# Attention and mixture-of-experts block: earlier token gathers, one shared unit and the shared down products between expert pairs, final sums in PSUM

### What is the reference?

```python
x = layernorm(x + attention(x))          # 2048 rows of 256
logits = x @ gate_w.T                    # 32 experts, the best 3 of 8 groups kept
topk_w, topk_idx = top_k(softmax(masked), 6); topk_w *= 16
# slot = expert*48 + position, tokens past 48 in an expert dropped
buf = zeros(E*C+1, h).at[slot].set(x[tok_idx])
xb = buf[:E*C].reshape(E, C, h)
g, u = split(einsum("ech,ehf->ecf", xb, w_gate_up))      # f = 2*176
yb = einsum("eci,eih->ech", silu(g) * u, w_down)
out = einsum("tk,tkh->th", topk_w, yflat[slot])
gs, us = split(x @ ws_gate_up)                            # 2*352
out = out + silu(gs) * us @ ws_down
return layernorm(x + out)
```

### Which lines change?

Twelve gathers are issued earlier, among the last products of the shared units, and four more behind the second scatter. The twelfth shared unit (number 11) moves behind the gate and up product of pair 1, into PSUM banks 2 and 3. Shared down products 0 to 11 stand one pair later than before; 12 to 15 go straight into the PSUM place of the final sum. The transposes of the third and fourth group of token rows stand behind pairs 2 and 5, not 1 and 4. The final sum of `yacc` and the two tables is made by matmuls with the identity in PSUM; `yacc` is added there ahead of the tables. VectorE takes its statistics and ScalarE its input from PSUM, and the stores are eight of two tiles each, issued by SyncE, in place of sixteen by ScalarE.

```diff
--- before.py
+++ after.py
@@ -111,6 +111,12 @@
 SHARED_FIRST = 5
 SHARED_SECOND = 7
 SHARED_THIRD = 8
+SHARED_FOURTH = 11
+FILL_UP = {0: 11}
+FILL_DOWN = {p: p - 1 for p in range(1, 13)}
+ADDED = len(FILL_DOWN)
+SLOT_TURNS = {2: 2, 5: 3}
+SUM_BANKS = [0, 1, 4, 5, 6, 7, 2, 3]
 
 
 def block_kernel(nc, x, xT_d, wqkv_d, wo_d, qn, kn, cos_d, sin_d, gw_d, wgu_d, wd_d, wsgu_d, wsd_d, out):
@@ -279,7 +285,13 @@
         et_done, et_read = sem("et_done"), sem("et_read")
         ey_done, ey_evac, added = sem("ey_done"), sem("ey_evac"), sem("added")
         acc_in = [sem(f"acc_in{k}") for k in range(NT // 2)]
-        var2, rln2, nmr_done, norm_done, out_done = sem("var2"), sem("rln2"), sem("nmr_done"), sem("norm_done"), sem("out_done")
+        sum_done, var2, rln2, nmr_done, norm_done, out_done = sem("sum_done"), sem("var2"), sem("rln2"), sem("nmr_done"), sem("norm_done"), sem("out_done")
+
+        def sum_place(i):
+            return ps[:, SUM_BANKS[i // 2], D * (i % 2):D * (i % 2) + D]
+
+        def shared_bank(n):
+            return 4 + 2 * (n % 2) if n < SHARED_FOURTH else 2
 
         block = ctx.enter_context(nc.Block())
         x_v = x.rearrange("(i p) d -> p i d", p=P)
@@ -358,7 +370,10 @@
             for k in range(NT // 2):
                 sp.dma_start(accA[:, 2 * k:2 * k + 2, :], accA_v[:, 2 * k:2 * k + 2, :]).then_inc(acc_in[k], 16)
                 sp.dma_start(accB[:, 2 * k:2 * k + 2, :], accB_v[:, 2 * k:2 * k + 2, :]).then_inc(acc_in[k], 16)
-            sp.wait_ge(out_done, 16 * NT)
+            for k in range(NT // 2):
+                sp.wait_ge(norm_done, k + 1)
+                sp.dma_start(out_v[:, 2 * k:2 * k + 2, :], accA[:, 2 * k:2 * k + 2, :]).then_inc(out_done, 16)
+            sp.wait_ge(out_done, 16 * (NT // 2))
 
 
         @block.tensor
@@ -538,10 +553,10 @@
             def shared_up(n):
                 tc, (f0, fn) = n // 3, SFC[n % 3]
                 if n >= 2:
-                    pe.wait_ge(gu_read, n - 1)
+                    pe.wait_ge(gu_read, n - 1 if n < SHARED_FOURTH else n)
                 for u in range(2):
                     for k in range(KC):
-                        last = mm(ps[0:fn, 4 + 2 * (n % 2) + u, :], wsgu[:, k, SI * u + f0:SI * u + f0 + fn],
+                        last = mm(ps[0:fn, shared_bank(n) + u, :], wsgu[:, k, SI * u + f0:SI * u + f0 + fn],
                                   x1T[:, k, 512 * tc:512 * tc + 512], start=k == 0, stop=k == KC - 1)
                 last.then_inc(gu_done, 1)
 
@@ -576,12 +591,16 @@
                 if i % 4 == 0:
                     pe.wait_ge(act_done, 3 * (i // 4) + 3)
                 if i == 0:
-                    pe.wait_ge(slot_done, 1)
-                if i >= 2:
+                    pe.wait_ge(gu_read, SHARED_UNITS)
+                if 2 <= i < ADDED:
                     pe.wait_ge(sd_added, i - 1)
+                place_ = ps[:, 2 + i % 2, 0:D] if i < ADDED else sum_place(i)
                 for c, (f0, fn) in enumerate(SFC):
-                    last = mm(ps[:, 2 + i % 2, 0:D], actS[0:fn, c, P * i:P * i + P], wsd[0:fn, c, :], start=c == 0, stop=c == 2)
+                    last = mm(place_, actS[0:fn, c, P * i:P * i + P], wsd[0:fn, c, :], start=c == 0 and i < ADDED, stop=c == 2 and i < ADDED)
                 last.then_inc(sd_done, 1)
+
+            def add_rows(k, rows, start, stop):
+                return mm(ps[:, SUM_BANKS[k], :], ident[:, :], rows[:, 2 * k:2 * k + 2, :].rearrange("p i d -> p (i d)"), start=start, stop=stop)
 
             for n in range(1, SHARED_FIRST):
                 shared_up(n)
@@ -604,7 +623,7 @@
             for u in range(2):
                 last = mm(ps[:, 3, 0:PAIRS], lists[:, 1 - u:3 - u, :].rearrange("e k c -> e (k c)"), lane[:, u, :], start=u == 0, stop=u == 1)
             last.then_inc(slot_done, 1)
-            for n in range(SHARED_THIRD, SHARED_UNITS):
+            for n in range(SHARED_THIRD, SHARED_FOURTH):
                 shared_up(n)
 
 
@@ -623,7 +642,7 @@
                 pe.wait_ge(ew_in[p % WR], 32 * (p // WR) + 32)
                 pe.wait_ge(xbt_read, KC * (p // 4) + KC)
                 if p == 0:
-                    pe.wait_ge(gu_read, SHARED_UNITS)
+                    pe.wait_ge(gu_read, SHARED_FOURTH)
                 if p >= 2:
                     pe.wait_ge(eact_done, p - 1)
                 for c in range(KC):
@@ -660,12 +679,30 @@
                 if p + 1 < PAIRS:
                     gate_up(p + 1)
                 turn_act(p)
-                if p < NT:
-                    shared_down(p)
+                if p in FILL_UP:
+                    shared_up(FILL_UP[p])
+                if p in FILL_DOWN:
+                    shared_down(FILL_DOWN[p])
                 expert_down(p)
-                if p in (1, 4):
-                    for n in range(2 * KC + KC * (p // 4), 3 * KC + KC * (p // 4)):
-                        slots_turned(n)
+                if p in SLOT_TURNS:
+                    for c in range(KC):
+                        slots_turned(SLOT_TURNS[p] * KC + c)
+
+            pe.wait_ge(sd_added, ADDED)
+            for k in range(ADDED // 2, NT // 2):
+                add_rows(k, yacc, True, False)
+            for i in range(ADDED, NT):
+                shared_down(i)
+            pe.wait_ge(et_read, PAIRS)
+            pe.wait_ge(xbt_read, KC * 4)
+            for k in range(ADDED // 2):
+                if SUM_BANKS[k] == 6:
+                    pe.wait_ge(ey_evac, PAIRS)
+                add_rows(k, yacc, True, False)
+            for k in range(NT // 2):
+                pe.wait_ge(acc_in[k], 32)
+                add_rows(k, accA, False, False)
+                add_rows(k, accB, False, True).then_inc(sum_done, 1)
 
 
         @block.scalar
@@ -802,15 +839,15 @@
                 act.wait_ge(gu_done, n + 1)
                 if n >= SR:
                     act.wait_ge(act_done, n - SR + 1)
-                nc.scalar.activation(silu_s[0:fn, n % SR, :], ps[0:fn, 4 + 2 * (n % 2), :], ACT.Silu)
-                nc.scalar.activation(up_s[0:fn, n % SR, :], ps[0:fn, 5 + 2 * (n % 2), :], ACT.Copy).then_inc(gu_read, 1)
+                nc.scalar.activation(silu_s[0:fn, n % SR, :], ps[0:fn, shared_bank(n), :], ACT.Silu)
+                nc.scalar.activation(up_s[0:fn, n % SR, :], ps[0:fn, shared_bank(n) + 1, :], ACT.Copy).then_inc(gu_read, 1)
 
             for n in range(2):
                 shared_halves(n)
 
             act.wait_ge(diff_done, 1)
             nc.scalar.activation(wts[:, :, :], wts[:, :, :], ACT.Exp).then_inc(e_done, 1)
-            for n in range(2, SHARED_UNITS):
+            for n in range(2, SHARED_FOURTH):
                 shared_halves(n)
             def expert_silu(p):
                 act.wait_ge(egu_done, p + 1)
@@ -832,13 +869,15 @@
             for p in range(PAIRS):
                 if p + 1 < PAIRS:
                     expert_silu(p + 1)
+                if p in FILL_UP:
+                    shared_halves(FILL_UP[p])
                 expert_out(p)
 
-            for i in range(NT):
-                act.wait_ge(nmr_done, i + 1)
-                nc.scalar.activation(accA[:, i, :], yacc[:, i, :], ACT.Identity, bias=nmr[:, i:i + 1], scale=lnr[:, i:i + 1]).then_inc(norm_done, 1)
-                act.wait_ge(norm_done, i + 1)
-                act.dma_start(out_v[:, i, :], accA[:, i, :]).then_inc(out_done, 16)
+            for k in range(NT // 2):
+                act.wait_ge(nmr_done, k + 1)
+                for i in (2 * k, 2 * k + 1):
+                    last = nc.scalar.activation(accA[:, i, :], sum_place(i), ACT.Identity, bias=nmr[:, i:i + 1], scale=lnr[:, i:i + 1])
+                last.then_inc(norm_done, 1)
 
 
         @block.gpsimd
@@ -970,21 +1009,37 @@
                 nc.gpsimd.tensor_tensor(actS[0:fn, c, 512 * tc:512 * tc + 512], silu_s[0:fn, n % SR, :], up_s[0:fn, n % SR, :],
                                         ALU.mult).then_inc(act_done, 1)
 
-            for n in range(SHARED_UNITS):
-                shared_product(n)
-
-            pool.wait_ge(place_done, 2)
-            pool.wait_ge(x1_out, 16 * B)
-            pool.wait_ge(wts_out, 16)
-            for p in range(PAIRS):
+            def gather(p):
                 nc.gpsimd.indirect_dma_start(xg[:, p, :], None, x1_d, bass.IndirectOffsetOnAxis(ap=toki[:, p:p + 1], axis=0)).then_inc(xg_in[p // 4], 16)
 
-            for p in range(PAIRS):
+            def scatter(p):
                 pool.wait_ge(ey_evac, p + 1)
                 if p:
                     pool.wait_ge(added, 16 * p)
                 nc.gpsimd.indirect_dma_start(acc_d, bass.IndirectOffsetOnAxis(ap=acci[:, p:p + 1], axis=0), ye[:, p % 4, :], None,
                                              compute_op=ALU.add).then_inc(added, 16)
+
+            for n in range(SHARED_THIRD):
+                shared_product(n)
+            pool.wait_ge(place_done, 2)
+            pool.wait_ge(x1_out, 16 * B)
+            pool.wait_ge(wts_out, 16)
+            for p in range(4):
```

(48 more changed lines are left out.)

### What did one profiled run look like?

The page is one execution under the profiler, slowest core; times in us unless marked ns, Lnnn a source line. Parts: engine busy times, 40 slices in busy tenths (PEclk is TensorE's granted clock), DMA queues, the critical chain, the costliest instruction groups (busy, mean ns, idle before and its releaser), DMA issues.

```text
span 1137.5 us, 20522 instructions
## 1 busy us (share of the span) xinstructions
PE 1009.9 (89%) x6256; PEld 821.5 (72%) x6256; DVE 843.9 (74%) x1388; ACT 701.5 (62%) x1159; POOL 634.0 (56%) x668
## 2 busy tenths in 40 slices
PE   4688999999999999999999999999999869769700
PEld 3567888888888888888888888888888655345400
DVE  3377888888888889898989888888888856322206
ACT  3465777777777777777777777777777604212203
POOL 0255666666666666666666666666666742352322
PEclk9899999999999999999999999999999968979955
DMA  9000000011101010000000000001000059159235
GB/s 328 29 29 29 29 28 28 28 34 40 37 19 36 23 32 28 28 28 28 28 28 28 28 28 28 28 28 45 29 28 19 1 155 254 19 157 251 32 55 189
DMA packets 47322, 65.97 MB, mean 58 GB/s; under 512 B 8032, under 2 KB 38720, under 8 KB 47296
## 3 DMA queue, kind: packets, MB, share of 16 engines
q1 hardware_dynamic: 41200, 58.55, 16.7%
q0 software_dynamic: 3072, 4.46, 2.3%
q10 hardware_dynamic: 3024, 2.64, 0.7%
HBM read 54.35 MB, written 11.29 MB: 58 GB/s over the span
## 4 chain that ended last, share of the span: by engine, by line
PE 75%; DMA 11%; DVE 6%; issue 3%; POOL 2%; ACT 1%; SPq 1%; POOLq 0%; ACTq 0%; DVEq 0%
PE ps L372 20%; PE ps L373 19%; PE ps L374 19%; PE ps L400 9%; DMA acc_rows<-ye,acci 7%; PE ps L406 4%; PE ps L544 2%; DMA qsq<-rq_rows 1%; DMA yacc<-in_x 1%; DVE prob_lo L1002 1%; POOL pacc L894 1%; PE ps L554 1%; DVE qhat_lo L1002 1%; POOL xg L980 1%; POOL lnr L990 1%
## 5 line engine op out<-in xcount | busy, mean ns | idle before, releaser
L1002 DVE TENSOR_TENSOR prob_lo<-praw,prob_hi 128x1024 fp32r<-128x1024 f32 (+7 forms) x256 | 313.6, 1253 | 3.1 <-ACT prob_hi L681 3.1
L877 POOL TENSOR_SCALAR_AFFINE_SELECT praw<-praw 128x128 f32<-128x128 f32 x256 | 120.2, 471 | 306.5 <-ACT praw L728 288.9
L894 POOL TENSOR_TENSOR pacc<-pacc,praw 128x768 f32<-128x768 f32 (+2 forms) x192 | 241.7, 1259 | 16.6
L722 ACT ACTIVATE praw<-ps,rk 128x1024 f32<-128x1024 f32 (+7 forms) x256 | 185.9, 740 | 86.9 <-PE ps L374 82.8
L681 ACT ACTIVATE prob_hi<-praw 128x1024 fp32r<-128x1024 f32 (+7 forms) x256 | 168.0, 683 | 1.3 <-POOL praw L877 1.3
L728 ACT ACTIVATE praw<-praw 128x1024 f32<-128x1024 f32 (+7 forms) x256 | 167.5, 681 | 0.0
L372 PE MATMUL ps<-qhat_hi,kT_hi 128*128 128x512 f32 (+3 forms) x384 | 136.0, 354 | 13.7 <-DVE qhat_lo L1002 13.3
L372 PE MATMUL ps<-prob_hi,vS_hi 128*128 128x512 f32 (+3 forms) x384 | 136.3, 355 | 4.0 <-DVE prob_lo L1002 4.0
L373 PE MATMUL ps<-qhat_lo,kT_hi 128*128 128x512 f32 (+3 forms) x384 | 133.7, 348 | 0.0
L374 PE MATMUL ps<-qhat_hi,kT_lo 128*128 128x512 f32 (+3 forms) x384 | 133.7, 348 | 0.0
L373 PE MATMUL ps<-prob_lo,vS_hi 128*128 128x512 f32 (+3 forms) x384 | 133.5, 348 | 0.0
(11 more groups left out here) (151 smaller groups left out, 1938.1 us busy)
## 6 DMA issues: line engine op xcount, KB each, us to landing
qsq<-rq_rows SPq DMA_DIRECT2D x32, 512.0 KB, 3.8
wgu<-in_wgu SPq DMA_DIRECT2D x16, 704.0 KB
wd<-in_wd SPq DMA_DIRECT2D x16, 352.0 KB
wraw<-in_wqkv SPq DMA_DIRECT2D x16, 256.0 KB, 3.6
acc_rows<-pacc SPq DMA_DIRECT2D x8, 512.0 KB, 10.9
wv<-in_wqkv SPq DMA_DIRECT2D x16, 128.0 KB, 2.1
woraw<-in_wo SPq DMA_DIRECT2D x16, 128.0 KB, 2.1
yacc<-in_x SPq DMA_DIRECT2D x1, 2048.0 KB, 13.8
```

Source lines behind the costliest of these rows:

```text
L722: nc.scalar.activation(praw[:, raw_at(b, j)], buf[:, P * j:T], ACT.Tanh, scale=rk[:, b, j:j + 1]).then_inc(tanh_done, 1)
L877: nc.gpsimd.affine_select(out=diag, in_=diag, compare_op=ALU.is_ge, fill=0.0, base=0, pattern=[[1, P]], channel_multiplier=-1).then_inc(ma ...
L894: nc.gpsimd.tensor_tensor(pacc[:, P * j:T], before, raw, ALU.add).then_inc(pacc_done, 1)
L1002: v.tensor_tensor(dst, x_, hi.bitcast(F32), ALU.subtract).then_inc(done, 1)
```

### How long did it take before?

| what | value |
|---|---|
| median of 3 runs | 1137.06 us (1132.92 to 1138.64) |
| the profiled execution | 1139.3 us, its span 1137.5 us |
| TensorE (PE) busy in the span | 1009.9 us (89%) |
| VectorE (DVE) | 843.9 us (74%) |
| ScalarE (ACT) | 701.5 us (62%) |
| GpSimd (POOL) | 634.0 us (56%) |
| chain that ended last, share of scatters from 930 us on | 37.3% |

### Did it help?

Change in run time: -1.5%.

The changed kernel took 1120.01 us (median of 4 runs, 1117.03 to 1122.51), against 1135.44 us for the kernel before (4 runs); the ratio is 0.9854, 95% interval 0.9831 to 0.9878. The profiled execution took 1122.51 us with a span of 1120.8 us, so the two spans differ by 16.7 us.

A forecast was written before the change was run, and what follows sets the result against it. The prediction took one chain as the bound: last product, eight gathers, first pair on TensorE, sixteen scatters, table loads, final rounds. Head 7.5, less 1 for queued gathers, plus tail 4.5 gave 11 us gained: 1126 us, range 1118 to 1133.

The forecast's parts named there:

- The chain of scatters is the bound and slides as a whole: Sixteen dependent scatters before the final rounds: 88.6 us from 1015.32 to 1103.90, predicted to move earlier as one block.
- the four gathers queued between the second and the third scatter: In the scatter chain: gathers queued between two scatters while weights stream in may give back 1 us.
- The eighth gather lands 11 us earlier: Before the first scatter: gathers go after products 7 and 9, so the eighth lands near 995, not 1006.11.
- the twelfth shared unit, moved in front of the first pair's down product, costs 3.5 us net: Before the first scatter: unit costs 3.5 to 5 us, less a 1.3 us down product, plus its GpSimd product.
- 7.5 us remain: Before the first scatter: gain taken from earlier gathers after the moved unit's cost, 7.5 us.
- The tail: one round at half clock, seven at full, then 6 us: Final rounds with sums on TensorE: 3.6 us, seven of 1.85, about 6 us more, against 27; 4.5 us gained.
- The strongest way to the other side: Final sums and scatters: clock stays 0.50 for eight 3.6 us rounds, scatters stretch 7 us, giving 1138 us; slower 0.04.

### Why was the prediction right, and where its sizes were off?

The main cause of the measured gain: **the first scatter starts earlier, since the gathers no longer wait for all twelve shared products, and a chain of sixteen dependent scatters, whose length hardly changes, slides with it.** From the first scatter to the last landing it took 88.58 us before and 88.79 us after, and 88.2 to 90.3 us in the traces of all seven kernels timed; the start moved from 1015.32 to 1005.86 us, 9.46 us of the 16.7 between the two spans. Chance has little part in that: both executions came out of the attention within 0.7 us of one another (their first shared unit starts at 929.9 and 929.2 us). With only the gathers moved, the first scatter started 13.7 us earlier and the kernel ran at 0.9889 of the time before. The second cause is the shorter end, 26.15 us in place of 33.6; with only that, the kernel ran at 0.9917. The shared unit moved between the pairs is no part of the gain: it takes some of the first part back.

The steps of the forecast, one by one (it said 1126 us, 11 us gained; measured were 1120.01 us, 15.4 us gained, ratio 0.9854). In the spans it fell short by 5.7 us: 2.0 in the head, 0.8 in the scatters and 3.0 in the tail.

- *The chain of scatters is the bound and slides as a whole.* Right. The forecast allowed 1 us for the four gathers queued between the second and the third scatter; the chain grew by 0.2 us. GpSimd builds those gathers while it would wait for the second scatter's landing anyway, as the changed kernel's timeline of GpSimd shows (start us, us, what, idle before):

```profile
1014.04 1.01 POOL L1013 DMA_INDIRECT xg<-x_rows,toki  x1 [0.30 <-issue]
...
1020.66 1.61 POOL L1019 DMA_INDIRECT acc_rows<-ye,acci  x1 [1.81 <-DMA acc_rows<-ye,acci]
```

- *The eighth gather lands 11 us earlier, the twelfth shared unit, moved in front of the first pair's down product, costs 3.5 us net, 7.5 us remain.* The mechanism was right, both terms were off in the same direction. The eighth gather landed 12.3 us earlier (993.82 against 1006.11). The forecast let it land near 995 us; from the 987.5 us that it gave for the fifth gather, three steps of 1.25 us and a transfer of 2.7 us come to 994. From the landing to the first scatter the path took 12.04 us against 9.21, 2.8 us more. The unit took 3.45 us in the place of a down product of 1.30, as forecast, and the clock came back 0.4 us later. But the unit's product on GpSimd, 1.27 us, which a net of 3.5 us counts in full, cost some 0.3 us, because it ran largely beside ScalarE's evacuation of the rows to be scattered: those were ready at 1005.25 us, and GpSimd was free at 1005.70 (the timeline of ScalarE: start us, us, what):

```profile
1004.30 0.95 ACT L864 ACTIVATE ye<-ps,xg 64x256 f32<-64x256 f32 x2
```

- *What the move of that unit costs was measured against the wrong kernel.* The term that the forecast's head left out is the clock. With the unit gone from the front, TensorE was idle for 5.05 us before the eighth landing and the granted clock fell from 1.00 to 0.50, so that the first transposes and products took 5.6 us and not 3.6. With the unit put back in front, the stretch from the first gather to the first scatter was 21.1 us in place of 26.3 us: 2.0 us of the difference are the clock, 3.2 us the longer path. The forecast missed this because it compared with the kernel before, which pays for a fallen clock as well: there TensorE stood idle for 9.6 us from 991.7 us until the first gathered rows came. The net of 2.8 us against the kernel before hid a cost of 5.2 us against what the same gathers reach without the move.
- *The tail: one round at half clock, seven at full, then 6 us.* The new tail came out nearly as forecast, 16.86 us of sums against 16.55 and 5.9 us behind them, but in part by luck: the clock stood at 0.50 for 5.8 us, some 1.7 rounds and not one, and a round at full clock took 1.72 us and not the 1.85 of the sum (which no row gives; the shared unit's 3.5 us for four such products give 1.75). The two errors nearly cancel. The gain was 7.45 us and not 4.5, because the length of the old tail was read wrong. The forecast took the piece of the chain at 1110.35 us for the first round. It was the second; the chain enters VectorE there because the second load was what ended last. The timeline of VectorE in the kernel before shows the first:

```profile
1107.32 0.69 DVE L1336 TENSOR_TENSOR yacc<-yacc,accA 128x512 f32<-128x512 f32 x1 [26.61 <-DMA accB<-acc_rows]
...
1110.35 0.69 DVE L1336 TENSOR_TENSOR yacc<-yacc,accA 128x512 f32<-128x512 f32 x1 [0.33 <-DMA accB<-acc_rows]
```

  The old rounds thus took 30.2 us up to the end, not 27: 3 us of the 5.7 us that the forecast fell short by in the spans.
- *The strongest way to the other side, a clock that stays at 0.50 through the sums and scatters 7 us longer.* Neither came: the clock stood at 0.50 from 1098 to about 1103.9 us and at 1.00 from 1104 us, and the scatters took 0.2 us more. Nor does the sum of this way add up: eight rounds of 3.6 us and 6 us in place of 27, scatters 7 us longer and a head 7.5 us shorter give some 1144 us, not 1138. The Trainium skill, TensorE: Matmul & The Clock Gate, section "What's actually happening", calls the throttled level the default that activity releases, with 1.2 and 2.4 GHz as the levels; the trace agrees, with 0.50 and 1.00.

What the tail's gain is made of: with both tables still added by VectorE, but the bias made after the round's statistics and the stores halved in number, the round fell from 3.29 to 2.66 us and the tail from 33.6 to 30.1 us. With the sums on TensorE a round is 1.72 us at full clock (two products of 0.86 us), as the statistics of two successive rounds in the changed kernel show:

```profile
1106.39 0.76 DVE L1391 BATCH_NORM_STATS2 stats<-ps 128x6 f32<-128x256 f32 x2 [0.41 <-PE ps L603]
...
1108.11 0.76 DVE L1391 BATCH_NORM_STATS2 stats<-ps 128x6 f32<-128x256 f32 x2 [0.41 <-PE ps L603]
```

So about 3.5 us of the 7.45 come from the order and the stores, which needed no PSUM, and by subtraction about 4 us from the additions that left VectorE.

What the clock costs in the tail: little. With TensorE kept busy by twelve more products of the same rows until the loads landed, the first product ran at 1.00, but the second round then waited 1.52 us for its load, and the sums came to 15.8 us in place of 16.9. The timed ratio (0.9879, interval 0.9836 to 0.9921) shows no gain.

Left open: whether the unit in front makes the timed kernel faster. The traces say 5.2 us for the stretch, the timed medians 1116.39 against 1120.01 us, but their ratios to the kernel before overlap, and the two were not timed side by side. The profiled executions are the fastest of four with the unit in front and the slowest of four of the changed kernel, so their whole spans must not be compared: the one was ahead by 3.8 us already at its first shared unit (925.4 against 929.2 us), behind an attention that is the same in both. Why the attention's length differs by some us between executions stays open.

### What carries over to other kernels?

Where the end is set by a chain of dependent transfers, look at what the first of them waits for, and not at what runs beside the chain: here the gathers alone brought the first scatter 13.7 us forward, and the end followed. Taking filling work away from in front of a wait on TensorE is not free, even though TensorE has nothing else to do there: measure the path behind the wait, as the clock may fall with it. And before a stage's length is taken from the chain of waits, read the engine's own timeline: the chain shows where the last wait ended, not where the stage began.

### What did the runs show of the hardware?

- In the changed kernel a scatter-add of 128 rows of 1 KB landed in 3.6 to 3.9 us while little else moved, and in 5.5 to 8.0 us while the expert weights streamed (190 to 283 GB/s in all, in stretches of 9 to 10 us). Its first five scatters lie in the second stretch, the other eleven in the first. The Trainium skill, DMA: Bandwidth & Descriptors, section "Issuing engines are not separate DMA queues", has the queues of all engines share the same 16 DMA engines; the two levels agree with that, but no run here took the weights away.
- TensorE's clock survived 1.4 and 1.6 us of idleness in front of the eighth landing (gathers alone; unit in front), and was down at 0.50 after 5 us (the changed kernel). In the changed kernel it came back to 1.00 after 4.2 us of work, at 998 us, and after 5.8 us of work, at 1103.9 us.
- A batch-norm statistic of two tiles took VectorE 0.76 us from PSUM, as from SBUF (0.75), and ScalarE's scaling took 0.56 us a tile from PSUM against 0.60 from SBUF: reading the sums in place cost nothing that these durations show.
